# Normed rows of layer 0 written to DRAM slot by slot from the norm's tile, by SyncE's queue

## The edit

After the loads of a slot, SyncE's queue stores the normed rows of one group from `n3.h` straight to `rows_h`. GpSimd's copy to `H_all` and `H_all` itself go, and so do the eight stores of the routing stage with the two waits for them. VectorE's wait ahead of the next scaling of n3 (`h3_kept`) is now for that store's landing. `in_lane` gets an array of its own.

```diff
-        h3_kept = sig("h3_kept")
+        h3_kept = sig("h3_kept", 16)
...
+            def store_rows(z):
+                sp.wait_ge(n3.h_ready.sem, n3.h_ready.at(z))
+                sp.dma_start(env["rows_h"].rearrange("(p g) d -> p g d", g=G)[:, bass.ds(z, 1), :], n3.h[:, :].unsqueeze(1)
+                             ).then_inc(h3_kept.sem, 16)
...
                 for p in range(2):
                     load_scored(2 * e + 4 + p, p)
                     load_summed(2 * e + 2 + p, p)
+                    if e > 1:
+                        store_rows(2 * e - 4 + p)
                 load_ahead(e)
...
             with sp.Fori(1 + E, G // 2 - 1) as i:
                 for p in range(2):
                     load_scored(i * 2 + 2 + p, p)
                     load_summed(i * 2 + p, p)
+                    store_rows(i * 2 - 6 + p)
             for p in range(2):
                 load_summed(G - 2 + p, p)
+                store_rows(G - 8 + p)
+            for z in range(G - 6, G):
+                store_rows(z)
+            sp.wait_ge(h3_kept.sem, h3_kept.at(G - 1))
...
             def keep(z):
                 pool.wait_ge(h3T_ready.sem, h3T_ready.at(z))
                 pool.tensor_copy(HT_all[:, bass.ds(z, 1), :].rearrange("p g t -> p (g t)"), h3T[:, :]).then_inc(h3T_kept.sem, 1)
-                pool.wait_ge(n3.h_ready.sem, n3.h_ready.at(z))
-                pool.tensor_copy(H_all[:, bass.ds(z, 1), :].rearrange("p g d -> p (g d)"), n3.h[:, :]).then_inc(h3_kept.sem, 1)
...
-        @block.sync
-        def _(sp):
-            rows_h = env["rows_h"].rearrange("(p g) d -> p g d", g=G)
-            for n in range(NB):
-                r = slice(n * TG, (n + 1) * TG)
-                sp.dma_start(rows_h[:, r, :], env["H_all"][:, r, :]).then_inc(env["h_stored"], 16)
...
-        back, in_lane = HT_all, env["H_all"]
+        back, in_lane = HT_all, sb("in_lane", [P, G, P])
...
-            pool.wait_ge(env["h_stored"], 16 * NB)
...
-            dve.wait_ge(env["h_stored"], 16 * NB)
```

More of the change, by code:

```diff
@@ L131, in build_program @@
         HT_all = sb("HT_all", [P, G, P], c=layer0)
-        H_all = sb("H_all", [P, G, D], c=layer0)
         factors = ctx.enter_context(ExitStack())
@@ L136, in build_program @@
         ew_loaded = [ctx.enter_context(nc.semaphore(f"{n}_w_loaded")) for n in ("f0", "f1")]
-        rows_zeroed, h_stored = ctx.enter_context(nc.semaphore("rows_zeroed")), ctx.enter_context(nc.semaphore("h_stored"))
+        rows_zeroed = ctx.enter_context(nc.semaphore("rows_zeroed"))
         rows_h = nc.dram_tensor("rows_h", (G * P, D), F32, kind="Internal").ap()
@@ L153, in k @@
             return cst[:, COFF[name]:COFF[name] + CONST[name]]
-        env = dict(nc=nc, io=io, X=X, HT_all=HT_all, H_all=H_all, rows_h=rows_h, h_stored=h_stored,
+        env = dict(nc=nc, io=io, X=X, HT_all=HT_all, rows_h=rows_h,
                    hot_all=hot_all, count_all=count_all, row_i=row_i, expert_i=expert_i, b1c=b1c, slots1=slots1, rows1_in=rows1_in, rows1_out=rows1_out, rows1_zeroed=rows1_zeroed,
@@ L227, in attend_layer0 @@
 def attend_layer0(env):
-    nc, io, X, HT_all, H_all, LG, w, v, k, bo0, bo1 = (env[n] for n in ("nc", "io", "X", "HT_all", "H_all", "LG", "w", "v", "k", "bo0", "bo1"))
+    nc, io, X, HT_all, LG, w, v, k, bo0, bo1 = (env[n] for n in ("nc", "io", "X", "HT_all", "LG", "w", "v", "k", "bo0", "bo1"))
     ctx = Phase(nc, "a")
```

## What the kernel has to compute

```python
x = x + _L0_xattn_ref(_layernorm(x), ctx_1024, 32, ...)   # top 32 of 257 scores
x = x + _L0_attn_ref(_layernorm(x), ...)                  # 16 heads over 32 tokens
x = x + _L0_ffn_ref(_layernorm(x), ...)                   # top 1 of 8 experts, with a capacity

def _L0_ffn_ref(x, router_w, W1, b1, W2, b2):
    tokens = x.reshape(T, D)
    final_e = _route(tokens, router_w)
    out = jnp.zeros_like(tokens)
    for e in range(E):
        h = jax.nn.relu(tokens @ W1[e] + b1[e])
        out = out + jnp.where((final_e == e)[:, None], h @ W2[e] + b2[e], 0.0)
```

## The kernel as it stood

| | before |
|---|---|
| time, median of 3 runs (lowest, highest) | 1636.48 us (1635.72, 1636.9) |
| time of the profiled execution | 1637.16 us |
| span of the profiled execution | 1635.4 us |
| TensorE busy | 1406.1 us, 86% |
| VectorE busy | 1074.6 us, 66% |
| ScalarE busy | 818.2 us, 50% |
| GpSimd busy | 689.7 us, 42% |
| mean granted clock of TensorE | 0.938 |

### Profiler output for the unedited kernel

The page is one execution under the profiler, slowest core; times in us unless marked ns, Lnnn a source line. Parts: engine busy times, 40 slices in busy tenths (PEclk is TensorE's granted clock), DMA queues, the critical chain, the costliest instruction groups (busy, mean ns, idle before and its releaser), DMA issues. The chain is left out here.

```text
span 1635.4 us, 45111 instructions
## 1 busy us (share of the span) xinstructions
PE 1406.1 (86%) x14710; PEld 1049.4 (64%) x14710; DVE 1074.6 (66%) x3433; ACT 818.2 (50%) x2400; POOL 689.7 (42%) x1302
## 2 busy tenths in 40 slices
PE   4888888868987699999999999978999999957774
PEld 2666666646666566666666666656777777746662
DVE  3889989846222267777777777756777777852224
ACT  2555555522132267777777777744344443413330
POOL 1455555520545324444444444432224444364552
PEclk9999999969798889999999999989999999977887
DMA  6555533110100222121221212200000000013224
GB/s 196 164 175 192 192 123 123 59 52 1 34 27 26 83 70 72 58 74 58 72 73 59 74 58 71 71 7 1 1 4 14 13 10 13 14 35 85 75 73 160
DMA packets 78365, 113.05 MB, mean 69 GB/s; under 512 B 12480, under 2 KB 55753, under 8 KB 78160
## 3 DMA queue, kind: packets, MB, share of 16 engines
q1 hardware_dynamic: 71504, 100.02, 18.7%
q0 software_dynamic: 6784, 12.06, 2.3%
HBM read 78.95 MB, written 35.00 MB: 70 GB/s over the span
## 5 line engine op out<-in xcount | busy, mean ns | idle before, releaser
L1804 ACT ACTIVATE c_pr<-c_pS,c_nm 128x257 f32<-128x257 f32 x512 | 238.3, 471 | 97.7 <-DVE c_nm L1940 97.7
L1940 DVE TENSOR_REDUCE c_nm<-c_pS 128x1 f32<-128x257 f32 (+1 forms) x384 | 173.3, 506 | 42.4 <-PE c_pS L1684 42.3
L2262 ACT ACTIVATE s_k<-s_pK 128x512 f32<-128x512 f32 x128 | 76.4, 597 | 178.6 <-PE s_pK L2159 177.1
L1688 PE MATMUL c_pT<-cst,c_pr 128*128 128x128 f32 x1024 | 163.0, 284 | 0.0
L2159 PE MATMUL s_pK<-s_hT,AH 128*128 128x128 f32 x1024 | 137.9, 284 | 0.5 <-ACT s_hT L2257 0.5
L2159 PEld LDWEIGHTS s_pK<-s_hT,AH 128*128 128x128 f32 x1024 | 124.2, 195 | 21.4 <-ACT s_k L2262 18.2
L1688 PEld LDWEIGHTS c_pT<-cst,c_pr 128*128 128x128 f32 x1024 | 111.4, 142 | 37.7 <-issue 37.7
L2180 PE MATMUL s_pM<-BH,s_uT 128*128 128x128 f32 x1024 | 123.1, 280 | 1.4 <-DVE LG L2414 1.4
L2180 PEld LDWEIGHTS s_pM<-BH,s_uT 128*128 128x128 f32 x1024 | 120.2, 196 | 1.8 <-DVE LG L2414 1.8
L1949 DVE COPY c_prT<-c_pT 128x512 f32<-128x512 f32 x128 | 88.6, 692 | 24.1 <-PE c_pT L1688 18.7
L1684 PE MATMUL c_pS<-c_ks,c_qq 32*128 32x257 f32 x1024 | 92.7, 431 | 13.0 <-POOL c_qq L1856 8.5
(11 more groups left out here) (370 smaller groups left out, 3378.0 us busy)
## 6 DMA issues: line engine op xcount, KB each, us to landing
rows_in<-c_blank SPq DMA_DIRECT2D x32, 520.0 KB, 3.0
a_ctxT<-in_ctxT SPq DMA_DIRECT2D x32, 514.0 KB, 3.8
c_ctxT<-in_ctxT SPq DMA_DIRECT2D x128, 128.5 KB
a_ctxN<-in_ctxR SPq DMA_DIRECT2D x32, 512.0 KB, 4.2
f_hb<-rows_in SPq DMA_DIRECT2D x39, 130.0 KB
f_w<-in_f_w SPq DMA_DIRECT2D x16, 256.0 KB, 3.5
f_back<-rows_out SPq DMA_DIRECT2D x16, 256.0 KB, 6.3
a_ctxL<-in_ctxL SPq DMA_DIRECT2D x128, 16.0 KB, 3.6
```

What stands on the lines that cost most here:

```text
L1688: mm = pe.transpose(pT[:, c, j, :], pr[:, b % 2, j, c * P:(c + 1) * P], k("ident"))
L1804: act.activation(pr[:, b % 2, c, :], pS[:, c, 0:S], ACT.Exp, bias=nm[:, c:c + 1], accum_out=den[:, b % 2, c:c + 1]).then_inc(e_ready.sem, 1)
L1940: dve.tensor_reduce(nm[:, c:end], pS[:, c:end, 0:S], AX.X, ALU.max, negate=True).then_inc(max_ready.sem, 1)
L2262: act.activation(k2[:, c * HK:(c + 1) * HK, :], pK[:, c % 2, :, :], ACT.Copy).then_inc(k_ready.sem, 1)
```

## Forecast, written ahead of the run

The prediction took VectorE to bound layer 0's attention slots. 24 x 5.7 = 137 us of store waits plus some 5 us of other waits gave 142 us; with 5 us for the clock it forecast 1784 us, range 1745 to 1835.

## Measured

Run time went up by 10.4%.

The kernel after takes 1806.76 us (median of 8 runs, 1798.68 to 1810.32), the kernel before 1635.93 us beside it (8 runs): a ratio of 1.104, 95% interval 1.1019 to 1.1062. The change costs 171 us.

A forecast was written before the change was run, and what follows sets the result against it.

The forecast's parts named there:

- The removed work: GpSimd's copy of normed rows, 0.29 us a slot, and the routing stage's eight stores: removing them alone gives nothing.
- The ring: Layer 0's attention: scaling waits for the previous slot's store; 14.7 us a slot instead of 9.0, in 24 slots.
- the slots between: Two slots between, the final wait and 2 MB of factors in the queue: together some 5 us added.
- The length of the wait: Store issued at about 207.3, landing at about 210.6; scaling 5.7 us late, 24 slots: 137 us.
- The clock: TensorE idles over 5 us in each of these slots; some lowered clock (0.50, 1.2 GHz) may return: 5 us for all.
- no slack: Layer 0's attention, from the scale to the next slot's scores: VectorE, then sums and projections, 7.7 us without slack.
- The sum: Layer 0's attention: 137 us of store waits, some 5 us of other waits and 5 us for the clock.

## Looking back

### Why the time came out where it did

**The main cause.** The scaling of the third norm writes a tile that a transfer is still to read, and that transfer stands in SyncE's in-order queue behind a load that waits for the same slot's scores. That closes a ring: scores, SyncE's loads, store, scaling, VectorE's and TensorE's work, next scores. In 24 of the 38 slots VectorE waits 4.75 us for the store, 113.9 us in all. The other 56.5 us of the 171 are TensorE's: in the slot read it stands still for 5.5 us and then works at about half its clock for some 7 us, and VectorE waits for it 65.1 us in all where it waited 8.6. With two tiles in turn, so that a scaling waits for the store of two slots before, and with each store issued as late as in the change, the kernel took 1628.05 us (before beside it 1630.44). With one tile and the store issued ahead of the slot's loads it took 1640.85 us (before 1635.58).

**The removed work was worth nothing: right.** The prediction held GpSimd's 32 copies of 0.29 us and the eight stores of the routing stage to be off the path. The kernel with two tiles lacks them as well, has the new stores, and is 0.14% faster than before (interval 0.01% to 0.27%), so all of it together is worth some 2 us.

**The ring and the number of its slots: right.** The prediction let it close in the 24 slots whose store stands behind the load that waits for the scores; the trace shows 24 waits for a store. When the store was moved between the slot's loads, right behind the one that waits for the scores, the wait fell from 4.75 to 2.8 us a slot. The prediction added 5 us for the slots between, a last wait and 2 MB of weights in the queue; the trace shows no wait of the scaling for a store beside the 24, and the two parts above leave nothing of the loss for it.

**The length of the wait: too long by 1 us a slot.** The prediction took 5.7 us: the store issued 3.7 us after the end of the scores, landing 3.3 us later, and wanted 1.3 us after that end. Over the 24 slots it was issued 3.1 us after it, landed 3.0 us later and was wanted after 1.4 us. The landing had been taken from a transfer of 16 KB in place of a store. The two long parts seldom met in one slot: in the first 12 of the 24 SyncE issued sooner (2.8 us) and the store took longer (3.25 us), in the last 12 it was the other way round (3.4 and 2.7 us). 24 x 5.7 = 137 us were put down, and 113.9 were measured. The Trainium skill, DMA: Bandwidth & Descriptors, section Anatomy of one DMA, puts the fixed cost of a transfer at about 2.0 us, most of it the confirmation that the last byte has landed; that fit is for transfers issued by GpSimd. SyncE's stores of 64 KB took longer in the 24 slots (2.5 to 3.4 us), but the last five, with nothing issued shortly before them, landed in 1.5 us, so that 2.0 us is no lower bound here, and the measurement decides.

**The clock: the step that failed.** The prediction saw that TensorE would be idle for over 5 us in each slot, and that its clock is at 0.50 where it has little to do, and then put 5 us on it "for all", without a working. VectorE's waits for TensorE grew by 56.5 us, 2.4 us a slot, eleven times as much. The prediction had also said that from the scaling to the next scores there is no slack. Both belonged together: in a chain without slack slower matmuls lengthen the slot, and the way from the scaling to the start of the next scores grew from 7.07 to 9.88 us in the slots read. That the clock is the reason was tested: with 15 unused products computed in the gap the wait for the store stayed (114.2 us), the waits for TensorE fell by 35.4 us, and the time fell by 34 us to 1772.53. The other 21 us stayed; the clock was still lowered behind a rest of 2.1 us, for a shorter time, and whether that accounts for all of them was not tested. The Trainium skill describes this, TensorE: Matmul & The Clock Gate, section HAM oscillation: a matmul loop that waits for a transfer in every round drops to the lower clock each time and starts every round cold. The trace agrees: 0.55, 0.50 and 0.58 in the 7.5 us after the gap.

**The sum.** 137 + 5 + 5 = 147 us were put down, 114 + 57 = 171 measured. The wait was 23 us too large, the other waits 5 us too large and the clock 52 us too small, so that 1784 us came near 1806.76 us in part by luck: the errors offset each other. The range up to 1835 us was left for the clock and held it.

### What to carry to other kernels

A store from a tile that is written anew in each round belongs either ahead of every load in its queue that waits for this round's work, or behind a second tile: its cost is not its bytes but when it lands. When a new wait leaves TensorE idle in every round of a loop, count the wait and then, once more, TensorE's work behind it at half the clock, unless that work has slack; look at the clock in the windows right after a gap, since the mean of the stage (0.77 here) does not say where it is low. Here the second part was a third of the loss, and shortening the wait from 4.75 to 2.8 us a slot left it whole.

### What was not expected of the hardware

- The clock's cost did not follow the length of the gap: with gaps of 5.5 us and of 3.7 us between TensorE's matmuls, VectorE's waits for TensorE were 65.1 and 64.7 us. In the gap itself the clock is still shown at 1.00; the lower level falls on the work behind it.
- An idle time of 2.1 us behind 3.6 us of unused products still brought 0.61 and 0.71 in the two windows of 2.5 us that follow. Whether products up to the very arrival of the rows would keep the clock at 1.00 was not tried.
- How long a store of 64 KB took went with what was issued around it. The change's 32 stores (shortest, median and longest, us from issue to landing):

```profile
DMA to landing us min/median/max: 1.5/2.8/3.4
```

The 1.5 us are those of the last five, with nothing issued shortly before them. In the 24 slots the mean was 3.0 us behind the small loads and, in the kernel that issues the store between the loads of 514 and 512 KB, 3.5 us. In the kernel that issues it ahead of them the mean of the same 24 stores was 2.8 us, and the one right behind 2 MB of weights took 6.4 us and made VectorE wait for 3.7 us. That this wait is why that kernel is 5 us above before is not shown, as its profiled execution has the wait and took 1632.88 us.
